# Weighing a pair of turned blocks in two halves, in a twelve-layer selective scan

**Trace summary.** How to read it: one execution, slowest core, us unless ns; L and a number is a source line. 1 busy time by engine, 2 the same in 40 slices (tenths; PEclk the granted TensorE clock), 3 DMA queues, 4 the chain that set the end, 5 groups by cost and what they waited for, 6 DMA issues and landing times. The chain is left out here.

```text
span 18830.1 us, 400222 instructions
## 1 busy us (share of the span) xinstructions
PE 16540.7 (88%) x117033; PEld 9411.3 (50%) x117033; DVE 17188.5 (91%) x16550; ACT 16942.8 (90%) x28657; POOL 16362.5 (87%) x7204
## 2 busy tenths in 40 slices
PE   7888888888888888888888888888888888888886
PEld 4555554555555555555555555555555455555553
DVE  7999999999999999999999999999999999999997
ACT  7999998999999999999999999999999999999995
POOL 7888888888888888888888888888888888888884
PEclk9999999999999999999999999999999999999998
DMA  4444444444444444444444444444444444444443
GB/s 142 135 133 135 134 132 133 131 133 134 135 132 133 136 135 129 135 136 132 135 133 134 133 133 132 135 136 133 135 134 134 135 132 131 135 136 133 133 133 107
DMA packets 1502686, 2507.10 MB, mean 133 GB/s; under 512 B 345552, under 2 KB 345952, under 8 KB 1486688
## 3 DMA queue, kind: packets, MB, share of 16 engines
q1 hardware_dynamic: 1500128, 2477.15, 42.2%
HBM read 2337.97 MB, written 146.99 MB: 132 GB/s over the span
## 5 line engine op out<-in xcount | busy, mean ns | idle before, releaser
L742 POOL TENSOR_TENSOR du<-u,bB 128x1024 f32<-128x1024 f32 x6144 | 14428.9, 2386 | 1049.2 <-DVE hE L818 595.9
L453 PE MATMUL psT<-const,hE 128*128 128x128 f32 x49152 | 7734.7, 288 | 1756.8 <-ACT hT L612 1715.5
L651 ACT ACTIVATE psA<-delta,negA 128x512 f32<-128x512 f32 x12288 | 8591.4, 699 | 754.1 <-DVE hE L818 666.2
L453 PEld LDWEIGHTS psT<-const,hE 128*128 128x128 f32 x49152 | 5466.3, 144 | 5945.8 <-ACT hT L612 4179.1
L818 DVE TENSOR_TENSOR_SCAN hE<-psA,hE,du 128x512 f32<-128x512 f32 x6144 | 7482.3, 1268 | 599.9 <-ACT psA L651 551.5
L612 ACT ACTIVATE hT<-psT 128x512 f32<-128x512 f32 x12288 | 7342.7, 598 | 603.4 <-PE psT L453 545.2
L818 DVE TENSOR_TENSOR_SCAN hE<-psA,du 128x512 f32<-128x512 f32 x6144 | 7131.5, 1206 | 528.3 <-ACT psA L651 513.9
L481 PE MATMUL psY<-hT,pick 128*32 128x256 f32 x49152 | 4215.9, 416 | 147.1 <-issue 77.4
L481 PEld LDWEIGHTS psY<-hT,pick 128*32 128x32 f32 x49152 | 1365.3, 151 | 2435.8 <-issue 1376.5
L569 PE MATMUL psD<-xp,w 128*128 128x512 f32 x3072 | 1659.5, 623 | 1.8 <-ACT xp L690 1.7
L784 POOL TENSOR_TENSOR u<-delta,xf 128x1024 f32<-128x1024 f32 x192 | 456.7, 2379 | 645.7 <-DVE delta L866 645.7
(11 more groups left out here) (111 smaller groups left out, 9550.4 us busy)
## 6 DMA issues: line engine op xcount, KB each, us to landing
bB<-b_rows SPq DMA_DIRECT2D x6144, 256.0 KB, 3.5
pick<-c_rows SPq DMA_DIRECT2D x1536, 256.0 KB, 3.8
w<-w_in SPq DMA_DIRECT2D x96, 1047.0 KB, 4.9
xc<-x_layers SPq DMA_DIRECT2D x192, 512.0 KB, 7.0
x_res<-x_layers SPq DMA_DIRECT2D x192, 512.0 KB, 6.2
x_layers<-x_res SPq DMA_DIRECT2D x192, 512.0 KB, 3.5
b_rows<-rows SPq DMA_DIRECT2D x384, 32.0 KB, 2.8
c_rows<-spread SPq DMA_DIRECT2D x384, 32.0 KB, 3.0
```

The source lines that it names most:

```text
L453: return pe.matmul(out, data, ident, start=start, stop=stop, is_transpose=True, skip_group_check=True)
L651: nc.scalar.activation(psA[:, h, :], delta[:, q % 2, h, :], ACT.Exp, scale=negA[par][:, h, n:n + 1]).then_inc(dA_ready, 1)
L742: nc.gpsimd.tensor_tensor(du[:, s % 4, :, :], u[:, q % 2, :, :], bB[:, ring, :].unsqueeze(1).broadcast_to([P, H2, T]), ALU.mult).then_inc( ...
```

**Starting point.**

- time, median of 3 runs: 18809.45 us (18808.38 to 18816.83)
- the profiled execution: 18831.84 us, span 18830.1 us
- granted TensorE clock, mean: 0.966
- TensorE matmuls busy: 16540.7 us, 88%
- VectorE busy: 17188.5 us, 91%
- ScalarE busy: 16942.8 us, 90%
- GpSimd busy: 16362.5 us, 87%

**Computes.**

```python
def _ssm(x, dbc_w, dtp_w, dtp_b, A_log, Dp):
    A = -jnp.exp(A_log)
    dbc = jnp.einsum('bld,ed->ble', x, dbc_w)
    delta, Bm, Cm = jnp.split(dbc, [DT_RANK, DT_RANK + D_STATE], axis=-1)
    delta = jax.nn.softplus(jnp.einsum('blr,dr->bld', delta, dtp_w) + dtp_b)
    dA = jnp.exp(delta[..., None] * A)
    dBu = delta[..., None] * Bm[:, :, None, :] * x[..., None]
    def step(h, inputs):
        dA_t, dBu_t, C_t = inputs
        h = dA_t * h + dBu_t
        y = jnp.einsum('bdn,bn->bd', h, C_t)      # 16 states summed with C
        return (h, y)
    ...
    return y + x * Dp

def _block(x, p):                                 # 12 layers
    ...                                           # layer norm
    xp = jnp.einsum('bld,ed->ble', xn, pw) + pb
    z = jax.nn.silu(xp)
    xf = jax.nn.softplus(jnp.einsum('bld,ed->ble', xp, cfw) + cfb)
    x1 = _ssm(xf, dbcw, dtpw, dtpb, alog, dp)
    xr = xp[:, ::-1, :]
    xb = jax.nn.softplus(jnp.einsum('bld,ed->ble', xr, cbw) + cbb)
    x2 = _ssm(xb, dbcw, dtpw, dtpb, alog, dp)[:, ::-1, :]
    return x1 * z + x2 * z + skip
```

**Modification.**

`weigh` gets an argument `v` and does two of its four matmuls for each value: strips 0 and 1, which need the copy of half 0, then strips 2 and 3, which need the copy of half 1. The first call stays at the start of the step, ahead of the turn of half 0; the second stands behind the dense work of part 0, ahead of the turn of half 1. `weighed` is signalled by the second call alone. Since `on_vector` returns False, all copies are ScalarE's.

```diff
-            def weigh(i, par, q, k, w):
-
-                if w == 0:
+            def weigh(i, par, q, k, w, v):
+
+                if w == 0 and v == 0:
                     wait(pe, pick_loaded[k], 16 * (SEGS * i + q + 1))
-                if on_vector(k, w, 1):
-                    wait_half(pe, i, q, k, w, 0)
-                wait_half(pe, i, q, k, w, 1)
-                for b in range(4):
+                wait_half(pe, i, q, k, w, v)
+                for b in (2 * v, 2 * v + 1):
                     mm = pe.matmul(psY[b * STRIP:(b + 1) * STRIP, w, :], pick[:, k, :, 4 * w + b],
                                    hT[:, slot(4 * k + w), b // 2, b % 2, :], start=False,
                                    stop=(k == GROUPS - 1 and q != 1), skip_group_check=True)
-                mm.then_inc(weighed, 1)
+                if v:
+                    mm.then_inc(weighed, 1)
...
                 if exists(done[0]):
-                    weigh(done[0], par if m >= WEIGH else 1 - par, *done[1:])
+                    weigh(done[0], par if m >= WEIGH else 1 - par, *done[1:], 0)
                 if exists(now[0]):
                     turn_half(*now, 0)
                 others(0)
+                if exists(done[0]):
+                    weigh(done[0], par if m >= WEIGH else 1 - par, *done[1:], 1)
                 if exists(now[0]):
                     turn_half(*now, 1)
                 others(1)
```

**Estimate beforehand.** TensorE was taken to bound the dense steps, waiting for ScalarE's copy in light ones. Of 3,070 us added, perhaps 2,100 are absorbed and some 950 reach the end: 19,760 us, range 18,950 to 20,500.

**Effect.** The kernel now needs 9.1% more time.

The changed kernel takes 20,537.32 us (20,533.79 to 20,541.66) against 18,813.14 us, a ratio of 1.0915 with a 95% interval of 1.0901 to 1.0929. That is 1,724 us more, outside the predicted range by 37 us.

A forecast was written before the change was run, and what follows sets the result against it.

The forecast's parts named there:

- The strips run side by side: In TensorE's weighing, the four 32-column strips run in parallel, so two strips take as long as four.
- 0.55 us for a half, 0.5 us more a step: Each weighing half takes 0.55 us, 1.1 us for both against 0.60: 0.5 us more in 6144 steps, 3,070 us.
- 2,100 us hidden in idle time: Light steps absorb perhaps 2,100 of the 3,070 us, mostly in TensorE's wait ahead of the second turn half.
- the forecast 950 us: Some 950 us, 5%, of the added TensorE time reach the end, through copies that find psT not yet turned.
- The waits don't lengthen: The second weighing half waits for a copy that the turn of the step before had already waited for.
- The other side: Four weighing records cost half of 0.60 us, balancing TensorE between turn halves: 18,540 us; chance of faster 0.10.

**Why the direction was right and the size wrong.**

**The main cause.** The kernel is 1,724 us slower, for the greater part because the weighing's four matmuls, each on 32 columns of weights, ran side by side, and two at a time take as long as four. A group of four matmuls (eight records) held the next turn off by 0.60 us; each of the two groups that replace it takes 0.59 us. That is 0.58 us more in each of 6,144 steps by the timeline, for the groups alone, and 3,421 us more in all by TensorE's busy time (16,540.7 to 19,962.0 us). Its idle time, 2,289 us before, took up 1,711 us of that; the other 1,710 us lengthened the span (18,830.1 to 20,539.9 us in the profiled executions). Two runs show the mechanism: with the matmuls of strips 2 and 3 left out of the kernel before, the time did not move (18,803.0 against 18,817.9 us, ratio 0.9992, interval 0.9982 to 1.0001); with the weighing cut by columns, so that all four strips work in both groups, the kernel took 19,265.8 us in place of 20,537.3. So the idle strips are worth 1,272 us of the 1,724; the other 453 us are what two full groups at these two places cost over one group, and how they divide into the fixed cost of a group, the parting of the two turns and the new place was not measured.

**The strips run side by side: right.** The prediction said that two strips take as long as four, from records of 431 ns of which eight span only 0.67 us. The trace confirms it: four records begin together before the change, two after it. "TensorEngine Tiling (Array Packing)" of the Trainium skill, under Key Properties, says that different tiles can run their weight loads and matmuls in parallel; the trace and the run without two strips agree with it.

**0.55 us for a half, 0.5 us more a step: slightly too low.** The prediction put each of the two new groups at 0.55 us, an estimate. Measured were 0.59 us for a half and 3,421 / 6,144 = 0.557 us more busy time a step. That made 3,421 us in place of the 3,070 forecast, 351 us of the miss. A separate group of 256 columns consists of 0.40 us of streaming and 0.19 us that each group pays whatever its size, as the run with 128 columns gives (0.39 us for a group), if the fixed part is the same in both. The sum also left out that the second group parts the two turns of a step: where nothing stood between them they held off the next weighing by 1.02 us together, and now by 0.59 us each.

**2,100 us hidden in idle time: the larger error.** The step as the prediction put it was that light steps hide most of the 3,070 us in TensorE's wait for the copies, and that some 2,100 of its 2,289 us of idle time are filled so. Only 1,711 us were hidden, 389 us fewer. The wait that it named was 1,715.5 us in all, less than the 2,100 us; 1,532 us of it are gone (183.7 us are left), and the rest of the 1,711 us came from other gaps. Single waits ahead of a turn were also shorter than the 0.4 to 1.4 us that it gave: one at 9022.77 in the kernel before is 0.24 us. Of the 2,289 us of idle time before, about 173 us lie at the two ends, outside the scan loop, where no weighing stands. In the kernel before:

```profile
0.00:116.00 116.00, 52.57 (x99) 0.88 0.53 180
18600.00:18830.00 230.00, 120.73 (x308) 0.77 0.24 91
```

(us, TensorE's busy us, records, clock, two columns of DMA: 346 us with 173.30 us busy.) That leaves 2,289 - 173 = 2,116 us in the loop, so 2,100 meant that the added work would fill every gap. It did not: at 97% busy TensorE still idles 578 us, of which 352 - 177 = 175 us at the ends and about 403 us in the loop. The two terms, 351 and 389 us, together with the rounding of the forecast (3,070 less 2,100 is 970, put down as 950), are the whole miss between the forecast 950 us and the measured 1,710 to 1,724 us.

**"The waits don't lengthen": true of the wait it named, too narrow otherwise.** The prediction meant that the second half of the weighing waits for a copy that was long made. The matmuls of the weighing waited for copies for 69.6 us before and 30.3 us after. But moving a weighing also moves the signal that frees its slot, and delays what stands behind it. The whole weighing moved to the new place, uncut, took 19,129.9 us, 1.65% over the kernel before, at nearly the same busy time of TensorE (16,555.6 us), so nearly all of it was waiting. In the changed kernel the later signal costs nothing of its own: with a separate signal for each half, the kernel took 20,538.8 us, no less than 20,537.3, as TensorE is late there in nearly every step. What the place costs in the changed kernel was not measured by itself. Which part of the 312 us of the uncut weighing is the later signal (ScalarE waited some 132 us for it) and which the order of work was not taken apart.

**The other side** of the prediction was that four records cost half of the 0.60 us and the kernel gets faster by an even load. The run without two strips excludes it: half of the records cost 0.59 us.

**What to carry to other kernels.**

Before cutting a run of matmuls on narrow weights in two, look at how many records start together: records of 0.43 us of which eight span 0.67 us share the array, and half of them take as long as all. If such a group must be cut, cut it by its moving columns so that every strip is used in both parts (0.39 us for a part here, against 0.59 us), and count the fixed 0.19 us for each further group, and more where it parts work that stood together. And idle time of an engine at 88% is a budget only for the part that lies in the loop: here an addition of 3,421 us against 2,116 us of idle time in the loop filled 1,711 us of it.

**What the runs showed of the hardware beyond what was expected.**

A separate narrow group costs a fixed 0.19 us beside its streaming, and a turn's cost depends on what follows it. In the timeline of the changed kernel a turn holds off the next narrow group by 0.59 us (15.03 less 14.44 is a narrow group, 14.44 less 13.85 the turn), while a dense matmul with wide weights follows the turn at 9015.03 after 0.50 us:

```profile
9015.53 1.02 PE L554 MATMUL psD<-sq,ones 128*128 128x512 f32 x2
```

A turn followed by another turn is cheaper still. In the kernel before, eight transposes in a row hold off the next weighing by 40.03 - 39.01 = 1.02 us:

```profile
9039.01 1.09 PE L453 MATMUL psT<-const,hE 128*128 128x128 f32 x8
9040.03 0.67 PE L481 MATMUL psY<-hT,pick 128*32 128x256 f32 x8
```

With 0.59 us for the second turn, the first took 0.43 us. In the changed kernel a narrow group stands behind each of the two, which makes 1.18 us.

"TensorEngine Tiling (Array Packing)" of the Trainium skill, under Key Properties, says that changing the tiling mode, and not just the tile, drains TensorE. The difference between 0.59 us and 0.43 or 0.50 us, by what follows a turn, and the fixed part of each narrow group fit that rule; no run here measured a switch by itself. The change adds two switches to each step.

The mean granted clock of TensorE rose from 0.966 to 0.991 (of its two levels of 1.2 and 2.4 GHz, more of the time was at the upper) as the engine's busy share rose from 88 to 97%. The dense matmuls of line L569 before, L570 after, fell from 1,659.5 to 1,582.3 us at the same time: the median record stayed (595 and 593 ns), the mean fell from 623 to 597 ns. That fits fewer records at the lower level, though no run changed the clock alone. If it is the clock, the fuller engine gave a little back, far less than the cut took.
